# Taking the row maximum of the attention scores in two pieces in three of sixteen steps

## The diff under test

In steps 1, 2 and 3 the maximum is two instructions, over columns 0 to 1023 (banks 0 and 1) and 1024 to 3071, each with an accumulator of its own, and a third instruction takes the larger of the two columns of 128 values. The first piece waits for a new semaphore that TensorE raises when the last score product into bank 1 is done; the second waits for all the scores, as before. The other 13 steps keep one instruction.

```diff
-        gmax_p, bias = two("gmax_p", [P, 1]), two("bias", [P, 1])
+        gmax_p, gmax_a, gmax_b, bias = (two(n, [P, 1]) for n in ("gmax_p", "gmax_a", "gmax_b", "bias"))
...
+        s_early, s_part = sems("s_early", "s_part")
+        PARTED = (1, 2, 3)
...
-                early_keys(1, slice(0, 2))
+                early_keys(1, slice(0, 2)).then_inc(s_early, 1)
...
             def score_max(m):
-                dve.wait_ge(s_s, m + 1)
-                after(dve, s_zero, m - 1)
-                after(dve, s_tr, m - 1)
-                nc.vector.tensor_scalar(s_copy[m % 2][:, :], s_ps[:, :, :].rearrange("p a n -> p (a n)"), SCALE, None,
-                                        ALU.mult, ALU.max, accum_out=gmax_p[m % 2][:, :]).then_inc(s_max, 1)
+                flat = s_ps[:, :, :].rearrange("p a n -> p (a n)")
+                if m in PARTED:
+                    dve.wait_ge(s_early, m + 1)
+                    after(dve, s_zero, m - 1)
+                    k = PARTED.index(m)
+                    nc.vector.tensor_scalar(s_copy[m % 2][:, 0:1024], flat[:, 0:1024], SCALE, None,
+                                            ALU.mult, ALU.max, accum_out=gmax_a[k % 2][:, :]).then_inc(s_part, 1)
+                    dve.wait_ge(s_s, m + 1)
+                    nc.vector.tensor_scalar(s_copy[m % 2][:, 1024:SW], flat[:, 1024:SW], SCALE, None,
+                                            ALU.mult, ALU.max, accum_out=gmax_b[k % 2][:, :]).then_inc(s_part, 1)
+                    dve.wait_ge(s_part, 2 * k + 2)
+                    after(dve, s_tr, m - 1)
+                    nc.vector.tensor_tensor(gmax_p[m % 2][:, :], gmax_a[k % 2][:, :], gmax_b[k % 2][:, :], ALU.max).then_inc(s_max, 1)
+                else:
...
```

More of the change, by code:

```diff
@@ L911, in score_max @@
             def score_max(m):
-                dve.wait_ge(s_s, m + 1)
-                after(dve, s_zero, m - 1)
-                after(dve, s_tr, m - 1)
-                nc.vector.tensor_scalar(s_copy[m % 2][:, :], s_ps[:, :, :].rearrange("p a n -> p (a n)"), SCALE, None,
-                                        ALU.mult, ALU.max, accum_out=gmax_p[m % 2][:, :]).then_inc(s_max, 1)
+                flat = s_ps[:, :, :].rearrange("p a n -> p (a n)")
[12 more added lines that the diff above has]
+                else:
+                    dve.wait_ge(s_s, m + 1)
+                    after(dve, s_zero, m - 1)
+                    after(dve, s_tr, m - 1)
+                    nc.vector.tensor_scalar(s_copy[m % 2][:, :], flat, SCALE, None,
+                                            ALU.mult, ALU.max, accum_out=gmax_p[m % 2][:, :]).then_inc(s_max, 1)
             def score_bias(m):
```

## What the kernel has to compute

```python
qh = (q @ Wq.T).reshape(B, S, H, dh).transpose(0, 2, 1, 3)
kh = (k @ Wk.T).reshape(B, S, H, dh).transpose(0, 2, 1, 3)
vh = (v @ Wv.T).reshape(B, S, H, dh).transpose(0, 2, 1, 3)
scores = jnp.einsum('bhqd,bhkd->bhqk', qh, kh) / math.sqrt(dh)
scores = jnp.where(mask_pad == 0, NEG, scores)
scores = jnp.tril(scores)
scores = jnp.where(scores == 0, NEG, scores)
attw = jax.nn.softmax(scores, axis=-1)
out = jnp.einsum('bhqk,bhkd->bhqd', attw, vh)
out = out.transpose(0, 2, 1, 3).reshape(B, S, E)
out = out @ Wo.T + bo
return layer_norm(out + res, gamma, beta)
```

## Where the time went without the edit

| | |
|---|---|
| Time, median of 3 runs | 160.55 us (159.67 to 160.71) |
| Time of the profiled execution | 161.16 us |
| Its span in the trace | 159.7 us |
| TensorE (PE) busy | 145.5 us, 91% of the span |
| VectorE (DVE) busy | 121.3 us, 76% |
| ScalarE (ACT) busy | 92.0 us, 58% |
| GpSimd (POOL) busy | 86.0 us, 54% |
| The 16 maxima on DVE | 53.7 us, 3354 ns each |
| The chain that ended last | PE 68%, DVE 14%, ACT 8%, POOL 4% |

### Profiler output for the unedited kernel

One profiled execution on the slowest core, in us unless ns is written; L12 is line 12 of the kernel. 1 busy time (PEld: TensorE's weight loads), 2 busy tenths in 40 slices (PEclk: granted clock), 3 DMA queues, 4 the chain that ended last, 5 costly groups with the idle time before them and its releaser, 6 DMA issues.

```text
span 159.7 us, 3305 instructions
## 1 busy us (share of the span) xinstructions
PE 145.5 (91%) x1249; PEld 96.2 (60%) x1249; DVE 121.3 (76%) x185; ACT 92.0 (58%) x125; POOL 86.0 (54%) x131
## 2 busy tenths in 40 slices
PE   7998999999999998999999999999999988889980
PEld 7666655565666666665656566666666656456430
DVE  6248483858887779958985899677976888997992
ACT  3215756493739481786559573868288646668420
POOL 5000506250443227586748744874757577895983
PEclk9999999999999999999999999999999999999997
DMA  5698000420023000601050012301020100010013
GB/s 154 192 290 225 28 4 0 137 64 0 0 66 135 0 2 3 200 0 47 25 174 23 4 66 68 129 4 66 0 70 0 66 2 0 4 68 0 4 66 133
DMA packets 8528, 10.05 MB, mean 63 GB/s; under 512 B 696, under 2 KB 6208, under 8 KB 8512
## 3 DMA queue, kind: packets, MB, share of 16 engines
q1 hardware_dynamic: 7968, 9.58, 19.1%
q10 hardware_dynamic: 544, 0.26, 0.6%
HBM read 7.74 MB, written 2.10 MB: 62 GB/s over the span
## 4 chain that ended last, share of the span: by engine, by line
PE 68%; DVE 14%; ACT 8%; POOL 4%; issue 3%; DVEq 0%; ACTq 0%; POOLq 0%
PE m_ps L507 19%; PE m_ps L576 10%; PE m_ps L525 9%; PE s_ps L535 8%; PE m_ps L604 6%; PE m_ps L583 4%; PE s_ps L541 4%; ACT prob L824 4%; ACT o_sb L831 3%; DVE y L999 3%; DVE stats L1004 3%; PE m_ps L596 2%; PE s_ps L628 2%; DVE s_copy L915 2%; DVE attn L979 2%
## 5 line engine op out<-in xcount | busy, mean ns | idle before, releaser
L390 POOL TENSOR_SCALAR_AFFINE_SELECT prob<-prob 128x512 f32<-128x512 f32 (+1 forms) x48 | 36.6, 790 | 54.6 <-ACT prob L824 54.6
L915 DVE TENSOR_SCALAR_CACHE_REDUCE s_copy<-s_ps 128x3072 bf16<-128x3072 f32 x16 | 53.7, 3354 | 13.3 <-PE s_ps L535 13.3
L824 ACT ACTIVATE prob<-s_ps,bias 128x2048 f32<-128x2048 f32 (+1 forms) x32 | 47.6, 1538 | 5.0 <-DVE bias L921 5.0
L535 PE MATMUL s_ps<-qz,kT_b 32*128 32x256 f32 (+1 forms) x192 | 31.8, 480 | 1.1 <-DVE kT_b L1024 0.6
L926 DVE TENSOR_TENSOR all_nonzero<-s_copy,all_nonzero 128x3072 bf16<-128x3072 bf16 x14 | 24.5, 1748 | 0.0
L535 PEld LDWEIGHTS s_ps<-qz,kT_b 32*128 32x128 f32 x192 | 15.4, 183 | 12.7 <-ACT prob L824 8.2
L541 PE MATMUL s_ps<-qz,kT_b 32*128 32x256 f32 x128 | 22.5, 426 | 0.1
L576 PE MATMUL m_ps<-prob,v 128*32 128x256 f32 x240 | 19.2, 391 | 0.0
L507 PE MATMUL m_ps<-xT_b,wq 128*128 128x256 f32 x64 | 17.0, 408 | 1.9 <-ACT o_sb L831 1.2
L831 ACT COPY o_sb<-m_ps 128x256 f32<-128x256 f32 x30 | 11.2, 372 | 9.1 <-PE m_ps L583 9.1
L525 PE MATMUL m_ps<-wv,cT_b 128*128 128x256 f32 x64 | 15.9, 392 | 0.4 <-ACT o_sb L831 0.2
(11 more groups left out here) (109 smaller groups left out, 196.9 us busy)
## 6 DMA issues: line engine op xcount, KB each, us to landing
xT_b<-in_xT_dram SPq DMA_DIRECT2D x8, 256.0 KB, 3.0
cT_b<-in_cT_dram SPq DMA_DIRECT2D x8, 256.0 KB, 3.6
x_b<-in_x_dram SPq DMA_DIRECT2D x8, 256.0 KB, 2.7
out_dram<-z SPq DMA_DIRECT2D x6, 256.0 KB, 2.2
wv<-in_WvT_dram SPq DMA_DIRECT2D x1, 256.0 KB, 2.9
wo<-in_WoT_dram SPq DMA_DIRECT2D x1, 256.0 KB, 4.2
out_dram<-y SPq DMA_DIRECT2D x2, 128.0 KB, 1.7
out_dram<-z SPq DMA_DIRECT2D x2, 128.0 KB, 1.8
```

The lines of the kernel that those rows point to most:

```text
L390: pool.affine_select(out=diag, in_=diag, compare_op=ALU.is_ge, fill=0.0, base=0, pattern=[[0, n] for n in free] + [[1, P]], channel_multip ...
L535: return nc.tensor.matmul(s_ps[:, EARLY_BANK[strip], at:at + (heads.stop - heads.start) * S], kT_b[p][rows, j, 0:P], qz[p][rows, j, heads, ...
L824: nc.scalar.activation(prob[m % 2][:, part], s_ps[:, :, :].rearrange("p a n -> p (a n)")[:, part], ACT.Exp, bias=bias[m % 2][:, :], scale= ...
L915: nc.vector.tensor_scalar(s_copy[m % 2][:, :], s_ps[:, :, :].rearrange("p a n -> p (a n)"), SCALE, None, ALU.mult, ALU.max, accum_out=gmax ...
```

## Measured

The kernel needs nearly the same time, 0.46% less.

| | before | after |
|---|---|---|
| Time, median of 13 runs each | 160.42 us (159.67 to 160.76) | 159.39 us (159.03 to 160.47) |
| Ratio of after to before | | 0.9954, 95% interval 0.9932 to 0.9976 |
| Time of the profiled execution | 161.16 us | 159.69 us |
| Its span | 159.7 us | 158.2 us |
| DVE busy, instructions | 121.3 us, 185 | 121.8 us, 194 |

By the ratio the kernel is 0.46% faster (interval 0.24% to 0.68%), which is 0.74 us of 160.42 us; the medians alone lie 1.03 us apart, but single runs of one kernel differ by over 1 us.

A forecast was written before the change was run, and what follows sets the result against it. Steps 1 to 3 were taken as a loop in which TensorE works nearly without a pause. Gains of 0.05 + 0 + 0.05, about 0.1 us of 160.55 us, gave 160.4 us, range 159.7 to 161.0 us.

The forecast's parts named there:

- What releases the transpose of the maximum in step 1: Step 1: TensorE's products with V and DVE's maximum end together, so an earlier maximum moves the transpose by about 0.05 us.
- The costs on DVE: Steps 1 to 3: pieces about 1.1 and 2.3 us, joining with its wait 0.3 us; maximum ready 0.3 to 0.8 us earlier.
- Step 2 passes nearly nothing on: Step 2: transpose could gain 0.1 us, but the chain goes through the second copy to the next projection; nearly nothing arrives.
- The added DVE work falls into idle time and so changes nothing: Steps 1 to 3: the added DVE work, some 0.4 us in each, falls into idle time.
- The way to a slower end: First piece reads score banks while ACT reads and TensorE writes: 0.4 us a step, 161.8 us; slower by over 1%: 0.03.

## Review

### Why the prediction was wrong

The prediction was 160.4 us, a gain of 0.1 us, and the measured gain is 0.74 us (0.39 to 1.09 us by the interval). **The main cause is a pause of 0.48 us that VectorE (DVE) made ahead of the residual add of step 5, and that the change removed only by adding 11 instructions to DVE's stream.** That it did was luck of place; nothing in the change aimed at it. Steps are timed here from DVE's reduction to the bias of one step to that of the next. Step 5 to step 6 went from 9.22 to 8.76 us when the pause was gone. The kernel before with a single idle clear added, and the maximum whole, has the same step at 8.78 us; the changed kernel with 11 other DVE instructions taken out has it at 9.19 us again.

The steps of the argument, one by one:

- **What releases the transpose of the maximum in step 1: right.** TensorE's products with V end just when DVE's maximum does, so an earlier maximum was to bring 0.05 us. Step 0 to 1 went from 8.48 to 8.43 us.
- **The costs on DVE: right.** The pieces were put at 1.1 and 2.3 us, and the maximum was to be ready 0.3 to 0.8 us earlier. They took 1.22 and 2.29 us, the joining instruction 0.16 us where 0.3 us was allowed with its wait. In step 1 the joined maximum was ready at 21.00 us and not at 22.41 us; less the 0.77 us by which the whole trace was ahead, that is 0.64 us earlier. DVE was then idle for 1.07 us until the transpose, where it had been 0.48 us: most of the shorter way turned into waiting.
- **Step 2 passes nearly nothing on: wrong, 0.14 us too little.** In the chain of waits before, step 2 goes through the second copy of the products into the next projection and not through the maximum, and that was taken for the only way. There is a second one: an earlier transpose gives an earlier exponential, and the second half of step 3's scores waits for the end of that. The timeline of all engines before, and then after, for these score weights:

```profile
34.62 0.30 PEld L535 LDWEIGHTS s_ps<-qz,kT_b 32*128 32x128 f32 x4 [0.60 <-ACT prob L824]
```

```profile
33.66 0.30 PEld L537 LDWEIGHTS s_ps<-qz,kT_b 32*128 32x128 f32 x4 [0.48 <-ACT prob L826]
```

  TensorE waits for ACT here in both, 0.60 us before and 0.48 us after. The load comes 0.96 us earlier in the trace after, and so does the bias of step 2 (31.27 and 30.31 us): the exponential passed all of it on. This is read from the two traces; no run tries it alone. Steps 1 to 3 gained 0.05 + 0.14 + 0.06 = 0.25 us where 0.05 + 0 + 0.05 was said.
- **The added DVE work falls into idle time and so changes nothing: the step that failed.** The instructions cost nothing where they stand, but only their duration was weighed. They also push every later DVE instruction on in its stream, and a pause that stands at a fixed place of the stream no longer fell ahead of step 5's add, where it lay on the chain. This term, 0.46 us, was missing. The pause could be read from the trace before: DVE was idle for 0.70 us ahead of that add, and the chain called 0.48 us of it an issue with no releaser. That added instructions would take it off the chain, only the runs showed.
- **The way to a slower end: did not come.** A collision of the first piece with ACT's reading of the score banks and TensorE's writing was priced at 0.4 us a step; all three steps became shorter, and ACT was busy for 92.0 us before and after.

0.25 + 0.46 us is 0.71 us, beside the 0.74 us of the ratio. The 0.77 us by which the trace after was ahead at the start are not part of the change: two traces of the unchanged kernel are 1.30 us apart there, by the moment at which TensorE's clock rises (last section).

### What to carry to other kernels

A change that adds or takes instructions can gain or lose by where the later ones of that engine come to stand, so before the gain is credited to the edit, split the two traces step by step and look for a difference in steps that the edit doesn't touch. Such a gain is a matter of place: one instruction more removed this pause, two brought a second one, 128 instructions further on, to the add of step 13 and gave back 0.35 us, and taking 11 away brought the first one back. An "issue" piece with no releaser on the chain, here 0.48 us, is worth a look before any larger idea.

### What the runs showed of the hardware

DVE's pause stands at a fixed place of its stream. Counting all that the trace records of DVE, waits included, it fell between the 63rd and 64th instruction in the kernel before, in its repeat, with two instructions added, and in the changed kernel with 11 taken out (with one added, DVE had an instruction of 1.75 us running there and no pause shows). A second one fell between the 191st and 192nd, 128 further on: 0.45 us between a wait and the add behind it with two added, and in the changed kernel 0.19 us idle ahead of an instruction of step 12 that otherwise follows after 0.03 us. It cost 0.44 us of step 5 and 0.35 us of step 13 where DVE came from a wait and had nothing running, and nothing where a long instruction or a wait for another engine covered it: in the changed kernel the first place falls in step 4, which takes 8.44 us there and also with 11 instructions taken out, when that step holds no such place.

The trace before has one transfer of instructions close behind the pause, from 60.02 us (the view of DMA queues from 59.5 to 61 us: queue, packets, MB, share):

```profile
q14 instruction: 1, 0.01, 2.2%
```

This packet, of 8192 bytes, goes with the place: it starts at 57.88 us with one instruction added, and at 48.58 us in the changed kernel. Another of that queue, at 57.49 us, doesn't: in all six traces it comes 0.74 to 0.80 us behind the bias of step 5. That the pause is the engine's step from one block of code to the next is therefore likely, but it is inferred from place and spacing; the packet starts after the pause, so it isn't the transfer that DVE waited for, and what happens within the 0.48 us stays open.

The Trainium skill, in "Runtime: NRT & Kernel Launch", section "Instruction fetch mechanics", says that an engine's instruction memory is refilled in blocks of 16 KiB, 256 instructions, and that the cost of crossing a boundary is mostly hidden. The measurements differ on DVE in the size: 128 instructions from place to place and packets of 8192 bytes. They agree with "mostly hidden": of two such places in each of six traces, eight cost their step nothing and four cost 0.35 to 0.44 us. The Trainium skill's "Vector Engine (DVE) Microarchitecture Reference", section "1.2 Instruction fetch and dispatch (NX sequencer)", gives an instruction 64 bytes, by which 128 of them are the 8192 bytes seen here.

The start of the kernel varied more than the whole gain: the bias of step 0 came at 14.41 and 13.11 us in two traces of the kernel before, and between 13.01 and 14.41 us in all six. It goes with TensorE's clock. In all six TensorE works without a break from 1.12 us on. In the changed kernel its 128x256 products then follow each other every 0.43 us until 5.74 us, where the trace records full speed, 2.4 GHz, for the first time, and every 0.21 us behind it, so by their pace TensorE ran at the lower level, 1.2 GHz, until there. That moment is 7.34 us in the kernel before, 4.72 us in its repeat, 7.22 and 4.09 us with one and two instructions added, and 7.12 us with 11 taken out: the later it is, the later the bias of step 0. The four products of the first key projection take 1.71 us before and 1.03 us after.
